# The stage between two attentions: keys by tokens as turned decayed keys, the normed chunk in its last place, another split of the score masks and another order on every engine

## The chip, the cores and the metric

One core of one Trainium2 chip runs the whole kernel. The metric is the device time in microseconds (us). In the rows TensorE is PE (its weight loads PEld), VectorE is DVE, ScalarE is ACT and GpSimd is POOL.

## The reference, cut to what matters

A transformer block over 4 sequences of 1024 tokens, width 128, 16 heads of 8. Layer 0 is softmax attention beside a mixture of experts. Layer 1, on the normed result of layer 0, is decayed linear attention ("retention") beside a feed-forward block with softmax attention of its own. What the changed stage computes:

```
x   = x + attention0(xn) @ Wo + moe0(xn)       # the residual; the two last terms are there already but for @ Wo
xn1 = layernorm(x)                             # the last stage needs it too
q, k, v = xn1 @ W_q.T, xn1 @ W_k.T, xn1 @ W_v.T
y   = (q k^T * decay, causal) @ v / sqrt(8)    # decay = gamma_head ** (i - j)
h   = rms(xn1) * n1_w                          # input of the second softmax attention
q2, k2, v2 = h @ wq.T, h @ wk.T, h @ wv.T      # q2 and k2 then go through an rms per head of 8
```

## The kernel before

The kernel has five stages behind one another: `stage_first`, softmax attention 0, `stage_between`, softmax attention 1, `stage_last`. The change is in `stage_between` and in `BetweenTail`, which does some of the work for its first chunk near the end of attention 0.

`stage_between` works on 8 chunks of 512 tokens (TC = 4 tiles of 128 tokens each), one after another, two chunks to a sequence. Each engine has a list of steps written out by hand, `behind(i, s, nxt)`: it finishes the current chunk and does the first half of the next one (`nxt`) between those steps; `ahead_all` does the first half of chunk 0. An engine takes its steps strictly in that order, so a step that waits holds all that stand behind it. Semaphores count the steps done (the names in `Done`).

The steps of one chunk, with their names and lines:

- **Front half.** `project_outputs` (PE, L1532) multiplies by Wo into bank 1; `residual` (DVE, L1325) adds it to x; `statistics` (DVE, L1333 to L1348), `powers` (POOL, L1171) and `norm` (DVE, L1355, four operations of one tile each) give the normed chunk xn in the room `oT`; `kept` (ACT, L1261) copies it to `xn1_all`. `turn_normed` (PE, L1539) transposes it into bank 0; `normed` and `scaled` (ACT, L1212, L1216) copy it out. `decayed` (PE, L1543) makes q and k with channels on partitions (banks 1 and 0), and `decays` (DVE, L1362) multiplies both by powers of gamma into `rqk`. `tokens` (PE, L1549) makes k and v a second time with tokens on partitions: k into bank 0, which `keys` (DVE, L1377) multiplies by a table `gktok` into `ktok`; v into bank 1, which ACT copies twice (L1229, L1238). `heads_of_q` masks q by head, two heads on ACT (L1223) and two on DVE (L1371).
- **Retention.** `scores` (PE, L1568) fills four banks for each of the four tiles t; of these 16 banks DVE masks two per tile by a multiplication (`mask`, L1384), and ACT copies two per tile (`copy`, L1246), whose upper part POOL then cuts (`cut_above`, L1177). `values` (PE, L1581 and L1585) uses them. `update` (PE, L1557) multiplies `ktok` and `vtok` for the state that DVE carries on (`step_of_state` L1390, `next_state` L1401). `output` (ACT, L1274) and `statistics_of_output` (DVE, L1435) take y.
- **Second attention's input.** `project` (PE, L1596) for each tile into bank 2, read by `projected` (ACT, L1253, L1255); `squared` (ACT, L1265), `sums_of_squares` (DVE, L1407), `means` (L1412), `inverses` (L1416), `root` (ACT, L1269), `scaled_heads` (DVE, L1421). `turn_heads` (PE, L1603) transposes q2, then k2, into the same bank 2; `high_part` (ACT, L1208), `left` (DVE, L1428) and `low_parts` (POOL, L1164, L1166) split each into three bf16 parts, which SyncE stores.

Two more DVE operations for the last sequence of attention 0 stand in two of the chunks: a reciprocal before chunk 1 (L1482) and `last_outputs` before chunk 4 (L748). In this stage PE's order of one chunk is WO, U, F0, S1, F1, V0, F2, S2, F3, V1, S3, turn of the next xn, V2, RQ, RK, V3, KK, TQ, VV, S0, TK, where F is `project`, S `scores`, V `values`, U `update`, KK and VV the two `tokens`, TQ and TK the two `turn_heads`.

## Time and profile before

| what | us |
|---|---|
| median of 3 runs | 1330.65 |
| lowest and highest | 1329.28, 1331.62 |
| the profiled execution's own time | 1331.11 |
| its span | 1329.4 |
| `stage_between` in it, from the first `tokens` to the last operation of POOL | 534.9 to 706.3 |

The span begins with the first instruction and ends with the last; 1.7 us of the execution's own time lie outside it. A busy share of an engine says nothing of a stage: for this change the windows and the timeline of 534.9 to 706.3 us are what is to be read.

### The profile page before, as it was taken

The page shows a single profiled execution, that of the slowest core. Times are in us where ns is not written, and L with a number is a line of the kernel's source. Part 1 is how long each engine was busy: PE and PEld are TensorE (multiplying, and loading weights), DVE is VectorE, ACT ScalarE, POOL GpSimd, SP SyncE. Part 2 cuts the span into 40 slices and gives each one's busy share as a digit, 9 for nine tenths or more (in the row PEclk, how much of TensorE's full clock was granted, in tenths as well). Part 3 has the DMA queues.
Part 4 walks back from the last instruction along what each step waited for, and adds up shares of the span by engine and source line. Part 5 has one row for each costly group of instructions (what it writes and reads, how often), then busy time and mean ns, then how long its engine had stood idle before and what let it go on. Part 6 is the DMA issues. An engine that isn't in the chain of part 4 may idle for free. (4 is left out here: it accounts for less than half of the span.)

```text
span 1329.4 us, 35589 instructions
## 1 busy us (share of the span) xinstructions
PE 1225.3 (92%) x11824; PEld 607.3 (46%) x11836; DVE 1080.0 (81%) x1916; ACT 909.5 (68%) x1928; POOL 329.9 (25%) x478
## 2 busy tenths in 40 slices
PE   3999699999999999999994899999999999999998
PEld 2778233333333332555652333333333334666666
DVE  6787899999999994899987899999999963555454
ACT  2232088888888888777770788988888886444542
POOL 2333021212222223445451122213122231000000
PEclk9999599999999999999995899999999999999999
DMA  5221132333323220022011232323223220000000
GB/s 175 84 83 60 54 104 65 91 93 84 114 78 110 83 91 22 8 87 76 26 49 56 70 110 66 117 66 117 81 84 114 63 60 7 26 9 17 8 9 17
DMA packets 60587, 90.90 MB, mean 68 GB/s; under 512 B 14736, under 2 KB 37456, under 8 KB 60368
## 3 DMA queue, kind: packets, MB, share of 16 engines
q1 hardware_dynamic: 60352, 88.95, 22.1%
q8 instruction: 51, 0.84, 0.3%
q10 hardware_dynamic: 144, 0.79, 0.2%
q14 instruction: 40, 0.33, 0.1%
HBM read 35.66 MB, written 15.73 MB: 39 GB/s over the span
## 5 line engine op out<-in xcount | busy, mean ns | idle before, releaser
L920 ACT ACTIVATE a_prob<-banks 128x512 f32<-128x512 f32 (+2 forms) x1152 | 540.8, 545 | 109.8 <-PE banks L1037 103.2
L958 DVE TENSOR_REDUCE a_mx<-banks 128x2 f32<-128x1024 f32 (+1 forms) x512 | 563.3, 1150 | 7.1 <-PE banks L1016 1.8
L1037 PE MATMUL banks<-qe,ke 64*128 64x512 bf16 (+3 forms) x1536 | 314.4, 330 | 11.0 <-ACT a_prob L920 8.9
L1053 PE MATMUL banks<-a_prob,vst 128*32 128x512 f32 (+3 forms) x3072 | 316.6, 498 | 0.7
L873 POOL TENSOR_SCALAR_AFFINE_SELECT a_prob<-a_prob 128x512 f32<-128x512 f32 x256 | 163.8, 640 | 576.9 <-ACT a_prob L920 548.5
L1016 PE MATMUL banks<-km,qm 64*128 64x512 bf16 (+3 forms) x1536 | 274.5, 343 | 30.8 <-DVE a_mx L958 16.2
L1037 PEld LDWEIGHTS banks<-qe,ke 64*128 64x128 bf16 x1536 | 99.9, 94 | 242.2 <-ACT a_prob L920 181.5
L1016 PEld LDWEIGHTS banks<-km,qm 64*128 64x128 bf16 x1536 | 83.1, 95 | 137.2 <-DVE a_mx L958 92.3
L955 DVE TENSOR_REDUCE a_mx<-banks 128x4 f32<-128x512 f32 (+1 forms) x128 | 119.7, 955 | 16.9 <-PE banks L1021 14.8
L1021 PE MATMUL banks<-ident_bf,late_bf 64*128 64x64 bf16 x2048 | 122.4, 195 | 0.0
L1021 PEld LDWEIGHTS banks<-ident_bf,late_bf 64*128 64x128 bf16 x2048 | 107.0, 98 | 30.3 <-issue 5.6
L917 ACT ACTIVATE a_prob<-banks 128x512 f32<-128x512 f32 (+1 forms) x192 | 90.3, 524 | 21.2 <-PE banks L1037 20.5
L1053 PEld LDWEIGHTS banks<-a_prob,vst 128*32 128x32 f32 x3072 | 66.9, 108 | 79.3 <-issue 60.2
L579 PE MATMUL banks<-weights,p_xw 128*128 128x128 f32 x512 | 69.1, 280 | 4.7 <-DVE p_xw L364 4.4
L2078 PE MATMUL banks<-v_all,weights 128*128 128x512 f32 x144 | 68.4, 603 | 1.7 <-POOLq L1841 1.7
L579 PEld LDWEIGHTS banks<-weights,p_xw 128*128 128x128 f32 x512 | 63.9, 191 | 11.0 <-DVE p_xw L364 9.1
L1989 DVE SCALAR_TENSOR_TENSOR e_a<-e_th,e_a 128x512 f32<-128x512 f32 x16 | 10.3, 688 | 61.9 <-ACT e_a L1886 61.9
L1177 POOL TENSOR_SCALAR_AFFINE_SELECT p_sc<-p_sc 128x512 f32<-128x512 f32 x64 | 41.0, 659 | 78.0 <-ACT p_sc L1246 78.0
L364 DVE TENSOR_TENSOR p_xw<-p_xnT,banks 128x512 f32<-128x512 f32 x64 | 43.3, 685 | 21.0 <-PE banks L574 17.3
L2078 PE MATMUL banks<-e_l,weights 128*128 128x512 f32 x128 | 58.1, 597 | 0.0
L2003 DVE SCALAR_TENSOR_TENSOR e_acc<-banks,e_wts,e_acc 128x96 f32<-128x96 f32 x128 | 31.8, 310 | 21.4 <-PE banks L2097 21.2
L1888 ACT ACTIVATE e_l<-banks 128x512 f32<-128x512 f32 x48 | 27.9, 596 | 30.6 <-PE banks L2078 30.5
(258 smaller groups left out, 1407.2 us busy)
## 6 DMA issues: line engine op xcount, KB each, us to landing
qe<-qm SPq DMA_DIRECT2D x32, 512.0 KB, 3.0
ke<-km SPq DMA_DIRECT2D x32, 512.0 KB, 3.8
qm<-scratch_q SPq DMA_DIRECT2D x192, 64.0 KB, 2.3
km<-scratch_k SPq DMA_DIRECT2D x192, 64.0 KB, 2.3
scratch_q<-p_parts SPq DMA_DIRECT2D x16, 384.0 KB, 2.9
...
ao_all<-oT SPq DMA_DIRECT2D x128, 32.0 KB
...
```

The source lines that it names most:

```text
L364: dve.tensor_tensor(xw[:, e % XR, :], xnT[:, s, :], c.ps[:, bW + e % SPREAD, :], ALU.mult).then_inc(weighted, 1)
L579: ins = pe.matmul(c.ps[:, bO + s, tile(j)], xw[:, e % XR, tile(j)], w_of(c, "f0_e")[:, e * D:(e + 1) * D], start=False, stop=(e == E0 - 1 ...
L873: pool.affine_select(out=blk, in_=blk, compare_op=ALU.is_ge, fill=0.0, base=0, pattern=[[0, G], [1, P]], channel_multiplier=-1).then_inc(m ...
L917: act.activation(prob[:, k % SLOTS, e:G:2, 0:w], c.ps[:, XB + x % XN, 0:2 * w].rearrange("p (r w) -> p r w", r=2), ACT.Exp, scale=DH ** -0 ...
L920: act.activation(prob[:, k % SLOTS, e, 0:w], c.ps[:, XB + x % XN, 0:w], ACT.Exp, scale=DH ** -0.5).then_inc(x_taken, 1)
L955: dve.tensor_reduce(mx[:, s, :, :, cl], c.ps[:, bank:bank + 2, 0:2 * w].rearrange("p a (r w) -> p a r w", r=2), AX_X, ALU.max).then_inc(s_ ...
L958: dve.tensor_reduce(mx[:, s, :, pairs[0], cl], c.ps[:, bank:bank + 2, 0:w], AX_X, ALU.max).then_inc(s_taken, 1)
L1016: ins = pe.matmul(c.ps[:, bank + a, to:to + w], c.qm[rows, s, at + P * qi:at + P * (qi + 1)], c.km[rows, s, at + k0:at + k0 + w], start=Tr ...
L1021: ins = pe.matmul(c.ps[:, bank + a, end:end + ROWS], c.late_bf[rows, P * h:P * (h + 1)], c.ident_bf[rows, rows], start=False, stop=h == 1)
L1037: ins = pe.matmul(c.ps[:, XB + x % XN, first:first + w], ke[rows, s, at + P * j:at + P * (j + 1)], qe[rows, s, at + q0:at + q0 + w], start ...
L1053: ins = pe.matmul(c.ps[32 * hh:32 * hh + 32, OB, q0 - CH * half:q0 - CH * half + w], c.vst[:, s, G * j + hh, :], prob[:, k % SLOTS, hh, 0: ...
L2078: ins = pe.matmul(c.ps[:, u % RB, :], cols, xfT[:, s, :] if src is None else hid[src][:, x, :], start=(x == kh[0]), stop=(x == kh[-1]))
```

## The change

- `tokens(…, 0)`, the second product for k, is dropped. `turn_keys` (PE) transposes the decayed keys in `rqk` instead: four transposes of a 128x128 tile for four products of the same size. As the powers of gamma are in them already, `keys` is a plain copy, and it is now done by ACT; the table `gktok` is gone (64 KB less to load at the start).
- `norm` writes xn straight to `xn1_all`, and `turn_normed` reads it there. ACT's `kept` is gone, and in `BetweenTail` POOL's copy L655. The wait on the moved outputs that stood before that copy is now in ACT's `keys`, since `ktok` lies in the room `oT`.
- Of the 16 score banks of a chunk DVE masks 6 (2, 1, 2, 1 for the four tiles) and not 8. ACT copies 10 and not 8, POOL cuts 10 and not 8.
- The order of every engine's list changes. On PE it becomes WO, F1, S1, F2, V0, F3, S2, turn of the next xn, V1, RQ, S3, RK, V2, TQ, turned keys, V3, TK, VV, S0, F0, U. Against the order before, F0 and U move ahead of WO, the turn and the q and k products move ahead by one or two steps, and TK is no longer between S0 and WO.

The diff, cut to its core:

```diff
+        self.ms_ready, self.r1_ready, self.made, self.decayed = (sem(n) for n in ("ms_ready", "r1_ready", "made", "decayed"))
+        self.xn, self.junk = c.xn1_all[:, 0:TC, :], c.yT_all[:, CH * (NCH - 1):CH * NCH].rearrange("p (t d) -> p t d", d=D)
...
-        pool.wait_ge(self.c.o_moved[0][0], MOVED * (1 + N // 2))
-        pool.tensor_copy(c.p3_xn[:, :, :], self.xn).then_inc(self.xn_kept, 1)
...
         "pe_a": ["WO", "T_XN", "RQ", "RK", "KK", "VV"],
-        "act_a": ["XNT", "HT", "QHEAD", "XN1"],
-        "dve_a": ["X1", "VAR", "XN", "RQ", "RK", "QHEAD", "KTOK"],
+        "act_a": ["XNT", "HT", "QHEAD"],
+        "dve_a": ["X1", "VAR", "XN", "RQ", "RK", "QHEAD"],
         "pool_a": ["RSTD"],
-        "act_v": ["VTOK", "VHEAD"],
-        "pe_b": ["U", "F0", "F1", "F2", "F3", "Y", "TQ", "TK"],
-        "act_b": ["F0", "F1", "F2", "F3", "SQ", "SQRT", "Y", "FQH", "FKH"],
-        "dve_b": ["HS", "QK", "YSTAT", "FQR", "FKR"],
+        "act_v": ["KTOK", "VTOK", "VHEAD"],
+        "pe_b": ["F0", "U", "F1", "F2", "F3", "TQ", "Y", "TK"],
+        "act_b": ["F0", "F1", "F2", "F3", "SQ", "SQRT", "FQH", "FKH", "Y"],
+        "dve_b": ["HS", "QK", "FQR", "FKR", "YSTAT"],
...
     SCORE_BANKS = (4, 5, 7, 3)
-    BY_VECTOR = (2, 2, 2, 2)
...
+            def behind(i, s, nxt):
+                ch = 2 * i + s
                 cut_above(i, s, 0, 2)
                 cut_above(i, s, 0, 3)
-            def behind(i, s, nxt):
-                ch = 2 * i + s
+                if nxt:
+                    powers(*nxt)
+                cut_above(i, s, 1, 1)
                 cut_above(i, s, 1, 2)
                 cut_above(i, s, 1, 3)
-                if nxt:
-                    powers(*nxt)
                 cut_above(i, s, 2, 2)
                 cut_above(i, s, 2, 3)
+                cut_above(i, s, 3, 1)
                 cut_above(i, s, 3, 2)
                 cut_above(i, s, 3, 3)
-                if nxt:
-                    cut_above(*nxt, 0, 2)
-                    cut_above(*nxt, 0, 3)
                 low_parts(ch, 0, "FQR")
                 low_parts(ch, 1, "FKR")
-            in_phases(pool, ahead_all, behind)
+            in_phases(pool, None, behind)
...
+            def keys(i, s):
+                act.wait_ge(done["pe_a"], at("pe_a", 2 * i + s, "KK"))
+                act.wait_ge(c.o_moved[0][0], MOVED * (1 + N // 2))
+                act.activation(ktok[:, :, :], c.ps[:, 0, :].rearrange("p (t d) -> p t d", d=D), ACT.Copy).then_inc(done["act_v"], 1)
...
-            def kept(i, s):
-                act.wait_ge(done["dve_a"], at("dve_a", 2 * i + s, "XN"))
-                act.activation(c.xn1_all[:, bass.ds(TB * i + TC * s, TC), :], xn[:, :, :], ACT.Copy).then_inc(done["act_a"], 1)
...
             def ahead_all(i, s):
                 heads_of_q(i, s, 0)
                 heads_of_q(i, s, 1)
+                keys(i, s)
                 value_tokens(i, s)
                 value_heads(i, s)
+            def behind(i, s, nxt):
+                projected(i, s, 0)
                 copy(i, s, 0, 2)
                 copy(i, s, 0, 3)
-            def behind(i, s, nxt):
-                projected(i, s, 0)
-                kept(i, s)
+                projected(i, s, 1)
+                copy(i, s, 1, 1)
                 copy(i, s, 1, 2)
-                projected(i, s, 1)
+                projected(i, s, 2)
                 copy(i, s, 1, 3)
-                projected(i, s, 2)
+                projected(i, s, 3)
+                squared(i, s)
+                if nxt:
+                    normed(*nxt)
                 copy(i, s, 2, 2)
                 copy(i, s, 2, 3)
-                projected(i, s, 3)
-                squared(i, s)
+                if nxt:
+                    scaled(*nxt)
+                root(i, s)
+                copy(i, s, 3, 1)
                 copy(i, s, 3, 2)
-                if nxt:
-                    normed(*nxt)
-                    scaled(*nxt)
                 copy(i, s, 3, 3)
-                root(i, s)
                 if nxt:
                     heads_of_q(*nxt, 0)
+                high_part(i, s, 0)
+                if nxt:
+                    heads_of_q(*nxt, 1)
+                    keys(*nxt)
+                high_part(i, s, 1)
                 output(i, s)
-                if nxt:
-                    heads_of_q(*nxt, 1)
-                high_part(i, s, 0)
                 if nxt:
                     value_tokens(*nxt)
                     value_heads(*nxt)
-                high_part(i, s, 1)
-                if nxt:
-                    copy(*nxt, 0, 2)
-                    copy(*nxt, 0, 3)
...
                 dve.wait_ge(done["pool_a"], at("pool_a", ch, "RSTD"))
-                dve.wait_ge(done["act_a"], at("act_a", ch - 1, "XN1"))
                 for j in range(TC):
-                    ins = dve.tensor_scalar(xn[:, j, :], c.x_all[:, bass.ds(t0 + j, 1), :], mv[:, j, 0:1],
+                    ins = dve.tensor_scalar(c.xn1_all[:, bass.ds(t0 + j, 1), :], c.x_all[:, bass.ds(t0 + j, 1), :], mv[:, j, 0:1],
                                             c.p3_powers[:, s, 0, j:j + 1], ALU.subtract, ALU.mult)
...
-            def keys(i, s):
-                ch = 2 * i + s
-                dve.wait_ge(done["pe_a"], at("pe_a", ch, "KK"))
-                dve.tensor_tensor(ktok[:, :, :], c.ps[:, 0, :].rearrange("p (t d) -> p t d", d=D), tab(c, "gktok").unsqueeze(1).to_broadcast([P, TC, D]),
-                                  ALU.mult).then_inc(done["dve_a"], 1)
             def mask(i, s, t, g):
...
-                keys(i, s)
                 mask(i, s, 0, 0)
             def behind(i, s, nxt):
                 mask(i, s, 0, 1)
+                step_of_state(i, s)
                 if nxt:
                     residual(*nxt)
-                step_of_state(i, s)
+                next_state(i, s, 0)
+                if nxt:
+                    statistics(*nxt)
+                next_state(i, s, 1)
                 mask(i, s, 1, 0)
-                mask(i, s, 1, 1)
-                next_state(i, s, 0)
-                if nxt:
-                    statistics(*nxt)
+                next_state(i, s, 2)
+                if nxt:
+                    norm(*nxt)
                 mask(i, s, 2, 0)
-                next_state(i, s, 1)
                 mask(i, s, 2, 1)
-                next_state(i, s, 2)
-                if nxt:
-                    norm(*nxt)
                 sums_of_squares(i, s)
                 means(i, s)
+                inverses(i, s)
+                if nxt:
+                    decays(*nxt, 0)
+                scaled_heads(i, s)
+                if nxt:
+                    decays(*nxt, 1)
                 mask(i, s, 3, 0)
-                inverses(i, s)
-                mask(i, s, 3, 1)
-                if nxt:
-                    decays(*nxt, 0)
-                    decays(*nxt, 1)
-                scaled_heads(i, s)
+                left(i, s, 0)
+                next_state(i, s, 3)
                 if nxt:
                     heads_of_q(*nxt)
+                left(i, s, 1)
                 statistics_of_output(i, s)
-                left(i, s, 0)
-                if nxt:
-                    keys(*nxt)
-                next_state(i, s, 3)
                 if nxt:
                     mask(*nxt, 0, 0)
-                left(i, s, 1)
             dve.memset(state[:, 0, 0, :], 0.0).then_inc(chain_b, 1)
             dve.wait_ge(chain_b, 1)
...
                     pe.wait_ge(chain_b, 1 + 5 * (ch - 1) + 1)
-                each("pe_a", lambda j: pe.transpose(c.ps[:, 0, tile(j)], xn[:, j, :], ident))
+                each("pe_a", lambda j: pe.transpose(c.ps[:, 0, tile(j)], c.xn1_all[:, TC * ch + j, :], ident))
...
-                ch = 2 * i + s
-                pe.wait_ge(done["dve_a"], at("dve_a", ch, ("RK", "RQ")[n]))
-                each("pe_a", lambda j: pe.matmul(c.ps[:, n, tile(j)], xnT[:, s, tile(j)], w_of(c, "a1_kv")[:, n * D:(n + 1) * D],
-                                                 start=True, stop=True))
+            def turn_keys(i, s):
+                pe.wait_ge(done["dve_a"], at("dve_a", 2 * i + s, "RK"))
+                each("pe_a", lambda j: pe.transpose(c.ps[:, 0, tile(j)], rqk[:, s, 1, tile(j)], ident))
+            def values_of(i, s):
+                pe.wait_ge(done["dve_a"], at("dve_a", 2 * i + s, "RQ"))
+                each("pe_a", lambda j: pe.matmul(c.ps[:, 1, tile(j)], xnT[:, s, tile(j)], w_of(c, "a1_kv")[:, D:2 * D], start=True, stop=True))
             def update(i, s):
                 ch = 2 * i + s
                 pe.wait_ge(done["act_v"], at("act_v", ch, "VTOK"))
...
             def ahead_all(i, s):
-                tokens(i, s, 0)
-                tokens(i, s, 1)
+                turn_keys(i, s)
+                values_of(i, s)
                 scores(i, s, 0)
+                project(i, s, 0)
+                update(i, s)
             def behind(i, s, nxt):
                 if nxt:
                     project_outputs(*nxt)
-                update(i, s)
-                project(i, s, 0)
+                project(i, s, 1)
                 scores(i, s, 1)
-                project(i, s, 1)
+                project(i, s, 2)
                 values(i, s, 0)
-                project(i, s, 2)
+                project(i, s, 3)
                 scores(i, s, 2)
-                project(i, s, 3)
+                if nxt:
+                    turn_normed(*nxt)
                 values(i, s, 1)
+                if nxt:
+                    decayed(*nxt, 0)
                 scores(i, s, 3)
                 if nxt:
-                    turn_normed(*nxt)
+                    decayed(*nxt, 1)
                 values(i, s, 2)
-                if nxt:
-                    decayed(*nxt, 0)
-                    decayed(*nxt, 1)
+                turn_heads(i, s, 0)
+                if nxt:
+                    turn_keys(*nxt)
                 values(i, s, 3)
-                if nxt:
-                    tokens(*nxt, 0)
-                turn_heads(i, s, 0)
-                if nxt:
-                    tokens(*nxt, 1)
+                turn_heads(i, s, 1)
+                if nxt:
+                    values_of(*nxt)
                     scores(*nxt, 0)
-                turn_heads(i, s, 1)
+                    project(*nxt, 0)
+                    update(*nxt)
...
         c.p3_xnT, c.p3_hT = (c.ke[:, :, :].bitcast(F32)[:, :, CH * k:CH * (k + 1)] for k in range(2))
-        c.p3_xn, c.p3_ktok = (c.oT[:, 0, CH * k:CH * (k + 1)].rearrange("p (t d) -> p t d", d=D) for k in range(2))
```

## Rows read from the trace of the kernel before

**Rows 1.** Windows of the whole core: length, each engine's busy time, granted clock, DMA.
```profile
630.00:650.00 20.00, 19.19 (x224) 11.96 (x216) 18.78 (x43) 15.43 (x32) 8.85 (x12) 1.00 0.08 26
```

**Rows 2.** Timeline of PE, 641.9 to 663.5 us: start, duration, engine, line, out<-in.
```profile
646.27 1.14 PE L1568 MATMUL banks<-p_qhead,qe 32*128 32x512 f32 x8
647.34 0.91 PE L1596 MATMUL banks<-weights,ke 128*128 128x384 f32 x2
648.18 1.08 PE L1581 MATMUL banks<-p_sc,vst 128*32 128x128 f32 x32
...
655.02 0.66 PE L1539 MATMUL banks<-tables,oT 128*128 128x128 f32 x4 [0.28 <-DVE oT L1355]
655.61 1.08 PE L1581 MATMUL banks<-p_sc,vst 128*32 128x128 f32 x32
...
656.95 1.88 PE L1543 MATMUL banks<-ke,weights 128*128 128x512 f32 x4
658.76 1.08 PE L1581 MATMUL banks<-p_sc,vst 128*32 128x128 f32 x32
...
660.09 1.06 PE L1549 MATMUL banks<-weights,ke 128*128 128x128 f32 x8
660.99 0.60 PE L1603 MATMUL banks<-tables,p_qk 128*128 128x128 f32 x4
661.42 1.06 PE L1549 MATMUL banks<-weights,ke 128*128 128x128 f32 x8
662.41 1.14 PE L1568 MATMUL banks<-p_qhead,qe 32*128 32x512 f32 x8
```

**Rows 3.** Timeline of PE, S0 of chunk 0 (window 537 to 541).
```profile
538.21 1.14 PE L1568 MATMUL banks<-p_qhead,qe 32*128 32x512 f32 x8 [1.23 <-issue]
```

**Rows 4.** Timeline of PE, S0 of chunk 7 (window 681 to 706).
```profile
682.69 1.14 PE L1568 MATMUL banks<-p_qhead,qe 32*128 32x512 f32 x8
```

**Rows 5.** Timeline of ACT, the copy that waits for VV.
```profile
662.52 0.60 ACT L1229 ACTIVATE p_vtok<-banks 128x512 f32<-128x512 f32 x1
```

**Rows 6.** Timeline of DVE, 643 to 663 us: steps from the residual on.
```profile
645.89 0.68 DVE L1325 TENSOR_TENSOR x_all<-banks,acc_all 128x512 f32<-128x512 f32 x1
...
648.63 0.34 DVE L1401 SCALAR_TENSOR_TENSOR p_state<-p_state,columns,p_step 128x128 f32<-128x128 f32 x1
648.90 0.86 DVE L1333 BATCH_NORM_STATS2 p_stats<-x_all 128x6 f32<-128x128 f32 x4
...
660.65 0.87 DVE L1371 TENSOR_SCALAR p_qhead<-qe,columns 128x512 f32<-128x512 f32 x2
```

**Rows 7.** Timeline of DVE, the first and the last of four `norm` operations (two windows).
```profile
653.23 0.64 DVE L1355 TENSOR_SCALAR oT<-x_all,p_mv,p_powers 128x128 f32<-128x128 f32 x1
...
654.63 0.33 DVE L1355 TENSOR_SCALAR oT<-x_all,p_mv,p_powers 128x128 f32<-128x128 f32 x1
```

**Rows 8.** Timeline of POOL beside the first `norm` operation: one cut.
```profile
653.15 0.64 POOL L1177 TENSOR_SCALAR_AFFINE_SELECT p_sc<-p_sc 128x512 f32<-128x512 f32 x1
```

**Rows 9.** Timeline of DVE, chunk 4: `last_outputs`, a held `next_state`, start of the statistics.
```profile
623.15 1.66 DVE L748 TENSOR_TENSOR ao_all<-ao_all,weights 128x1024 f32<-128x1024 f32 x1
...
627.83 1.23 DVE L1401 SCALAR_TENSOR_TENSOR p_state<-p_state,columns,p_step 128x128 f32<-128x128 f32 x1
628.99 0.86 DVE L1333 BATCH_NORM_STATS2 p_stats<-x_all 128x6 f32<-128x128 f32 x4
```

**Rows 10.** Timeline of POOL in chunk 4: the split of k2, then `powers`.
```profile
627.06 0.61 POOL L1164 CAST p_parts<-p_rest 128x512 bf16<-128x512 f32 x1
627.75 1.16 POOL L1166 TENSOR_TENSOR p_parts<-p_rest,p_parts 128x512 bf16<-128x512 f32 x1
...
631.27 1.65 POOL L1171 TENSOR_TENSOR p_powers<-p_bases,neghalf 128x8 f32<-128x8 f32 x1 [1.12 <-DVE p_bases L1348]
```

**Rows 11.** Timeline of DVE, chunk 7: the `left` step of k2.
```profile
703.58 0.75 DVE L1428 SCALAR_TENSOR_TENSOR p_rest<-banks,columns,p_parts 128x512 f32<-128x512 f32 x1 [1.39 <-ACT p_parts L1208]
```

**Rows 12.** Timeline of POOL, the last operation of the stage.
```profile
705.19 1.15 POOL L1166 TENSOR_TENSOR p_parts<-p_rest,p_parts 128x512 bf16<-128x512 f32 x1
```

32 lines of the change are left out of this document (14 added, 18 removed).

## The prediction

> **What bounds the kernel now.** I read first the windows of the whole core, to see which engine is full in this stage and at which clock: in 20 us PE is busy 19.19, DVE 18.78, ACT 15.43, POOL 8.85, and the granted clock is 1.00, its upper level (2.4 GHz) [rows 1]. PE is first, DVE close behind. Then the timeline of PE alone, where the distance from one start to the next is the price of a step when nothing holds it [rows 2]: S 1.07 us before F, F 0.84 before V, V 1.34, RQ and RK 1.81 together (0.90 each), a product of four tiles 0.90 (KK, and WO and U are alike), VV 0.99 before S, four transposes 0.43, or 0.59 before V. Almost every step starts at its price behind the one before; the exception is the turn of the next xn, idle 0.28 for DVE's `norm` [rows 2]. So the stage is a queue on PE with one small hole per chunk. A chunk is S0 to S0: 682.69 - 662.41 = 20.28 [rows 2, 4]; the seven from chunk 0 to chunk 7 take 682.69 - 538.21 = 144.48 [rows 3, 4], which is 2.5 more than 7 x 20.28: among it `last_outputs` of 1.66 in chunk 4 [rows 9], the reciprocal and ACT's table loads. The last chunk, from its S0 to the end of POOL, takes 705.19 + 1.15 - 682.69 = 23.65 [rows 4, 12].
>
> **What the change takes off PE.** Four transposes (0.43) for KK (0.90): 0.47 a chunk. With no hole at all the new list would be S0 1.07, F0 0.84, U 0.90, WO 0.90, F1 0.74 before S (my estimate: F before V less 0.10, since such neighbours overlap), S1 1.07, F2 0.84, V0 1.34, F3 0.74, S2 1.07, turn 0.59, V1 1.34, RQ 0.90, S3 1.07, RK 0.90, V2 1.34, TQ 0.43, turned keys 0.59, V3 1.34, TK 0.43, VV 0.99 = 19.43. That would be 0.85 less than 20.28 a chunk. DVE loses `keys` and two masks, three operations of the size of `residual`, 0.68 each [rows 6], some 2 us of 18.8; ACT gets one copy more than it loses two operations of (it loses `kept`, gains `keys` and two score copies); POOL gets two cuts of 0.64 [rows 8]. None of these three is then full, so their loads cost nothing by themselves. Only their order does.
>
> **Where the new order waits.** The turn of the next xn now stands right behind S2. Its chain begins at WO: product ready 1.10 after its start (as VV to ACT's copy, 661.42 to 662.52) [rows 2, 5]; `residual` 0.61 and `next_state` 0.27 to the start of the next operation (0.68 and 0.34 less the overlap of 0.07 that 648.63 to 648.90 shows) [rows 6]; `statistics` to the start of `powers` 2.28 (628.99 to 631.27) [rows 9, 10]; `powers` 1.65 and 0.03 [rows 10]; `norm` to the turn 1.79 (653.23 to 655.02) [rows 2, 7]. In that 1.79 two of the four operations run beside POOL's two cuts; the first takes 0.64 where the last, alone, takes 0.33 [rows 7, 8]: each cut holds one. In the new list three cuts (of t = 1) stand behind `powers`, all with their copies done, so a third operation is held: 0.31 more. Sum 1.10 + 0.61 + 0.27 + 2.28 + 1.68 + 2.10 = 8.04. Between the start of WO and the turn PE has WO, F1, S1, F2, V0, F3, S2 = 0.90 + 0.74 + 1.07 + 0.84 + 1.34 + 0.74 + 1.07 = 6.70. So PE waits 8.04 - 6.70 = 1.34 in each chunk, where it waited 0.28. Period: 19.43 + 1.34 = 20.77, half a microsecond more than 20.28. The gain is eaten by a wait that the new place of the turn makes. The bounds of this term are the third cut holding nothing (20.46), and all of it hidden (19.43).
>
> **The other steps, from this clock** (0 is S0, turn at 2.81 + 8.04 = 10.85): F2 at 5.5 needs ACT's F1, F3 needs F2 behind two copies of t = 1, and both are ready within 0.1; any such delay lies inside the 1.34 anyway. RQ, S3, RK, TQ find their inputs. V3 at 18.0 needs the three cuts of t = 3, whose first stands beside `scaled_heads`. No row shows that pair; it costs between 0 and one cut, 0.64; I take 0.1 on average over a chunk, since the third cut has some 0.5 of slack. VV, S0: below, under the first rival. `keys` on ACT ends 1.5 before U asks for it. The wait on the moved outputs is in ACT's queue ahead of all its later steps, but those outputs left in attention 0, so it is past. `last_outputs` stands ahead of DVE's second mask: the product for `residual` comes at 3.9, DVE would be there at 3.0, so 0.7 of 1.66 shows (before, nearly all), and the reciprocal not at all. ACT's table load at the head of chunks 2 and 4 delays the first cuts into `next_state`: 0.2 each, my estimate, bounds 0 and one cut. BetweenTail's copy L655 and the shorter table lay beside other work: nothing. Sum over seven: 7 x 20.77 + 7 x 0.1 + 0.7 + 0.4 = 147.2, against 144.48: **+2.7**.
>
> **The last chunk** has no next one, so no WO and no turn. F0 and U are done early, the four F come 2 us sooner, no mask stands between `inverses` and `scaled_heads`, and output and its statistics go behind the second `left`. Stepped through with the same prices: F3 at 7.0, `squared` done 9.6, `inverses` done 12.5, `scaled_heads` done 14.1, first `left` 15.6, V3 at 15.95 after its cuts, second `left` at 18.7 (before: 703.58 - 682.69 = 20.89 [rows 4, 11]). Behind it the 2.76 to POOL's end stay (703.58 to 706.34) [rows 11, 12]. So 21.45 for 23.65: **-2.2**, bounds -2.6 (cuts not held) and -1.5 (one more cut held). Sum: **+0.5**. The profiled execution took 1331.11, so it would be 1331.6; the median of the runs shown is 1330.65, 0.46 lower, and there the forecast is **1331.1**.
>
> **Rival 1, slower: the head copies are held by POOL's split of q2.** Now `left` of q2 ends just before DVE's two head copies (0.87 together, one 0.44) [rows 6], and S0 of the next chunk waits for these. POOL starts its cast 0.17 behind `left`, and the subtraction of 1.16 comes 0.69 after the cast's start [rows 10]. That subtraction holds DVE operations of this sort: a `next_state` of 0.34 took 1.23 and ended at 629.06, when the one of POOL from 627.75 was over [rows 9, 10]. From the start L = 18.3 of `left`, the second head copy comes at L + 1.3, the subtraction at L + 1.6, so by my walk it slips in ahead by 0.3. If the cast holds the first copy, it does not: the copies end at L + 2.8 + 0.4 = 21.5, S0 waits 0.75 for them, and the kernel gets slower by 7 x 0.75 = 5.2: 1336.3. It decides at 0.3 us of delay on DVE.
>
> The Trainium skill ("SBUF — State Buffer", section "SBUF: two separate sides") states that VectorE and GpSimd share one pair of ports under an exclusive lock, and that the loser waits for the whole instruction. By that rule a cast holds a head copy as well, which is this rival. The held operations beside the cuts agree with it; no row shows one beside a cast.
>
> **Rival 2, faster: the third cut holds nothing**, nor do those of t = 3. Period 20.46; 7 x 20.46 + 1.1 = 144.3, -0.2; last chunk -2.6: 1327.9. For it: POOL's cuts need their copies in time, and a late F2 on ACT delays the third. Against: DVE's operations were held by every cut beside them [rows 7, 8].
>
> **Rival 3, faster: PE's floor is reached.** 7 x 19.43 + 1.1 = 137.1, -7.4, and -2.2: 1321.1. It needs a chain 1.3 shorter than its own rows give.
>
> **Rival 4: something outside the walk**, the stage's edge or a wait that I passed over, +3 and more (1334).
>
> **How the numbers follow.** A measurement of this kernel can tell 0.2%, 2.7 us, from no change. Forecast 0.47, with its own range of 1328.5 to 1333.5 (each 0.3 a chunk is 2.1); rival 1 0.20; rival 2 0.18, of which 0.13 below the line of 1328.0; rival 3 0.05; rival 4 0.10. Faster: 0.13 + 0.05 and 0.02 of the forecast's tail = 0.2. Slower: 0.20 + 0.10 + 0.02 of the tail = 0.32. Within: 0.48. The range 1327.3 to 1337.0 leaves out rival 3, part of rival 2 and the far end of rival 4.
>
> **What would show it.** In PE's timeline the turn (L1539's successor) should be idle for over 1 us behind `norm`, at some 8.0 behind WO, S0 to S0 should be 20.6 to 20.9, three `norm` operations of four should take 0.6, and S0 should not wait for DVE. The last chunk should take 21.5 from its S0. An idle time ahead of S0, with a head copy of over 1 us beside the split, would be rival 1; a turn that follows S2 at once would be rival 3. The prediction is wrong if steps I took as covered (F2, F3, V3) wait longer than the hole at the turn, or if the last chunk keeps its length.

## The result, and the profile after

The changed kernel takes **1337.91 us** (median of 5 runs, 1335.82 to 1339.64) where the one before took 1330.76 (5 runs beside it, 1329.28 to 1331.62): a ratio of 1.0049, 95% interval 1.0038 to 1.0060. It is slower by 7.2 us. The prediction of 1331.1, no measurable change, was wrong, and so was the far end of its range, 1337.0.

| profiled execution | before | after |
|---|---|---|
| time, us | 1331.11 | 1338.35 |
| span, us | 1329.4 | 1336.6 |
| S0 of chunk 0 at | 538.21 | 538.55 |
| S0 of chunk 0 to S0 of chunk 7 | 144.48 | 152.71 |
| S0 of chunk 7 to the end of POOL in the stage | 23.65 | 22.55 |
| stage ends at | 706.34 | 713.81 |

All of the loss lies in the stage that was changed, whose end comes 7.47 us later; the span grew by 7.2. The stretch from S0 of chunk 0 to S0 of chunk 7 is called the body below. The S0 of the chunks stand at 538.55, 560.26, 581.21, 603.20, 624.15, 648.52, 669.46 and 691.26, so the periods (S0 to S0) are 21.71, 20.95, 21.99, 20.95, **24.37**, 20.94 and 21.80. Odd chunks, even chunks and chunk 4 differ, where the prediction had one period with small extras in chunks 2 and 4. Timeline of PE after the change (start, duration, engine, line, out<-in, idle before it and who ended that), chunks 2 to 5:

```profile
581.21 1.14 PE L1555 MATMUL banks<-p_qhead,qe 32*128 32x512 f32 x8
...
592.29 0.66 PE L1523 MATMUL banks<-tables,acc_all 128*128 128x128 f32 x4 [1.24 <-DVE acc_all L1349]
...
603.20 1.14 PE L1555 MATMUL banks<-p_qhead,qe 32*128 32x512 f32 x8 [0.54 <-issue]
...
614.02 0.66 PE L1523 MATMUL banks<-tables,acc_all 128*128 128x128 f32 x4 [1.34 <-DVE acc_all L1349]
...
624.15 1.14 PE L1555 MATMUL banks<-p_qhead,qe 32*128 32x512 f32 x8
...
636.04 0.66 PE L1523 MATMUL banks<-tables,acc_all 128*128 128x128 f32 x4 [1.88 <-DVE acc_all L1349]
636.62 1.94 PE L1568 MATMUL banks<-p_sc,vst 128*32 128x128 f32 x32
...
648.52 0.71 PE L1555 MATMUL banks<-p_qhead,qe 32*128 32x512 f32 x4 [0.77 <-issue]
...
651.23 1.06 PE L1516 MATMUL banks<-weights,ao_all 128*128 128x128 f32 x8
...
659.34 0.66 PE L1523 MATMUL banks<-tables,acc_all 128*128 128x128 f32 x4 [1.34 <-DVE acc_all L1349]
```

L1555 is S, L1523 the turn, L1568 V, L1516 WO. PE's idle time ahead of the turn is called the hole below. Before, it was 0.28 [rows 2], and S0 followed at once [rows 4]. Now every turn waits, mostly 1.34, which is the forecast hole to the hundredth, and stands 659.34 - 651.23 = 8.11 behind WO, where 8.04 was worked out. Besides, S0 waits 0.54 or 0.77 behind each even chunk, and from the turn to the next S0 it is 10.9 in chunks 0, 2 and 6 against 10.1 in odd ones (603.20 - 592.29 = 10.91, 624.15 - 614.02 = 10.13). The first V of chunk 4 after its turn takes 1.94 for the usual 1.08. The chain's last link, on DVE and POOL in chunk 5, against [rows 7, 8]:

```profile
657.21 2.07 DVE L1349 TENSOR_SCALAR acc_all<-x_all,p_mv,p_powers 128x128 f32<-128x128 f32 x4 [0.67 <-POOL p_powers L1166]
```

```profile
655.51 1.67 POOL L1166 TENSOR_TENSOR p_powers<-p_bases,neghalf 128x8 f32<-128x8 f32 x1 [2.35 <-DVE p_bases L1343]
657.14 1.81 POOL L1172 TENSOR_SCALAR_AFFINE_SELECT p_sc<-p_sc 128x512 f32<-128x512 f32 x3
```

Three cuts beside four `norm` operations of 2.07: three were held.

**Why S0 waits in even chunks.** Timelines of DVE and then of POOL, each first at the end of chunk 4 (its state step is a real one), then at that of chunk 5 (its state is set to zero at a sequence's end):

```profile
645.31 0.75 DVE L1416 SCALAR_TENSOR_TENSOR p_rest<-banks,columns,p_parts 128x512 f32<-128x512 f32 x1 [1.30 <-ACT p_parts L1200]
645.98 0.34 DVE L1389 SCALAR_TENSOR_TENSOR p_state<-p_state,columns,p_step 128x128 f32<-128x128 f32 x1
646.24 2.18 DVE L1365 TENSOR_SCALAR p_qhead<-qe,columns 128x512 f32<-128x512 f32 x2
...
667.84 0.17 DVE L1387 MEMSET p_state<- 128x128 f32 x1
667.92 1.11 DVE L1365 TENSOR_SCALAR p_qhead<-qe,columns 128x512 f32<-128x512 f32 x2
```

```profile
646.23 0.61 POOL L1159 CAST p_parts<-p_rest 128x512 bf16<-128x512 f32 x1 [1.89 <-DVE p_rest L1416]
646.93 1.21 POOL L1161 TENSOR_TENSOR p_parts<-p_rest,p_parts 128x512 bf16<-128x512 f32 x1
...
668.04 0.71 POOL L1159 CAST p_parts<-p_rest 128x512 bf16<-128x512 f32 x1 [1.71 <-DVE p_rest L1416]
668.84 1.21 POOL L1161 TENSOR_TENSOR p_parts<-p_rest,p_parts 128x512 bf16<-128x512 f32 x1
```

Two head copies took 0.87 before [rows 6]. Narrower windows show single ones, the first of chunk 4 and the second of chunk 5:

```profile
646.24 0.89 DVE L1365 TENSOR_SCALAR p_qhead<-qe,columns 128x512 f32<-128x512 f32 x1
...
668.20 0.83 DVE L1365 TENSOR_SCALAR p_qhead<-qe,columns 128x512 f32<-128x512 f32 x1
```

In chunk 4 the copies start 0.01 behind POOL's cast and take 2.18. The first has 0.89, so the cast holds it; the second then meets the subtraction, which ends at 648.14, and ends 0.28 behind it. In chunk 5 they start 0.12 ahead of the cast and take 1.11. The first is free, and the cast is stretched, 0.71 for 0.61; the second is held by that cast and ends 0.28 behind its end (669.03, 668.75), before it can meet the subtraction. What decides is whether a memset (0.17) or a state step (0.34) stands ahead of the copies. That is rival 1, in four chunks of seven.

**Chunk 4.** Windows of the core (length, busy time of PE, PEld, DVE, ACT, POOL, granted clock):

```profile
634.00:636.00 2.00, 0.16 (x4) 0.00 (x0) 2.00 (x5) 0.78 (x1) 1.65 (x3) 1.00 0.00 0
636.00:638.00 2.00, 1.96 (x32) 1.70 (x36) 2.00 (x3) 1.27 (x3) 0.02 (x1) 0.64 0.00 0
638.00:640.00 2.00, 2.00 (x16) 1.03 (x8) 1.61 (x3) 1.98 (x3) 1.20 (x2) 0.50 0.00 0
```

PE was nearly empty in the two microseconds ahead of the turn, and then the granted clock fell to 0.50, its lower level (1.2 GHz). Before, the windows 630 to 640 all show 1.00. The division of the last sequence (`last_outputs`, L743, 1.98 at 625.95) stands on DVE ahead of this chunk's residual.

**Theories going into the experiments.** A: one chain (WO, residual, statistics, powers, norm, turn) sets the hole; a race at the head copies adds to it; chunk 4 adds the division and the half clock. B, the rivals in the expectations: each hole only shows the next bound, and closing it brings no time.

### The profile page after: what moved, and what is told of

It reads as the page before. It is cut to its first block and busy times, and to the rows that moved or that the text cites. A ratio compares the mean times of both kernels' runs of the same rounds, so it can differ in the third digit from the quotient of the medians.

```text
span 1336.6 us, 35567 instructions
## 1 busy us (share of the span) xinstructions
PE 1224.8 (92%) x11792; PEld 605.3 (45%) x11804; DVE 1074.0 (80%) x1892; ACT 913.8 (68%) x1944; POOL 341.6 (26%) x493
## 5 line engine op out<-in xcount | busy, mean ns | idle before, releaser
L1172 POOL TENSOR_SCALAR_AFFINE_SELECT p_sc<-p_sc 128x512 f32<-128x512 f32 x80 | 51.3, 669 | 47.4 <-ACT p_sc L1244 47.4
L364 DVE TENSOR_TENSOR p_xw<-p_xnT,banks 128x512 f32<-128x512 f32 x64 | 43.3, 685 | 21.1 <-PE banks L574 17.4
L1979 DVE SCALAR_TENSOR_TENSOR e_a<-e_th,e_a 128x512 f32<-128x512 f32 x16 | 10.3, 688 | 61.8 <-ACT e_a L1876 61.8
L1993 DVE SCALAR_TENSOR_TENSOR e_acc<-banks,e_wts,e_acc 128x96 f32<-128x96 f32 x128 | 31.7, 311 | 21.7 <-PE banks L2087 21.5
```

## Experiments

Ratios are to the kernel before, run on the same chip beside each; its median was 1331.03 us beside the first four, then 1330.66 (5 to 8), 1330.59 (9 and 10) and 1331.48 (11). The changed kernel (1337.91) was run beside none of them, and these medians lie 0.9 apart, so a difference between an experiment and the changed kernel holds to about 1 us.

**1. Head copies ahead of the state step** (DVE; nothing else).

```diff
                 left(i, s, 0)
-                next_state(i, s, 3)
                 if nxt:
                     heads_of_q(*nxt)
+                next_state(i, s, 3)
                 left(i, s, 1)
```

> The changed kernel with one exchange in DVE's list: the two head copies stand before the last state step and no longer behind it, so they start 0.27 us earlier in chunks with a multiplying state step (0, 2, 4, 6). Theory A (the copies lose a race of a few hundredths of a microsecond against POOL's cast, are then held by cast and subtraction, and S0 waits for them): the copies fall from 2.18 us to about 1.1 in these chunks, S0 no longer waits its 0.5 to 0.8, S0 to S0 is near 20.95 in all regular chunks, the kernel 3 us faster than the changed one, about 1334.8. Theory B (the hold is covered, S0 would wait for something else just as long): no change, 1337 to 1338.5.

1336.28 us (1336.05 to 1337.79, 5 runs), ratio 1.0039 [1.0025, 1.0054]. No S0 waits, and the heads stand first and stretch the cast in all chunks that have a next one, as here (DVE, POOL):

```profile
666.47 1.23 DVE L1365 TENSOR_SCALAR p_qhead<-qe,columns 128x512 f32<-128x512 f32 x2
...
666.73 0.69 POOL L1159 CAST p_parts<-p_rest 128x512 bf16<-128x512 f32 x1 [1.72 <-DVE p_rest L1416]
```

From the turn to the next S0 it is now 10.3 in chunks 0, 2 and 4 and 10.1 in the others. The stage ends at 711.08 in its profile for 713.81, 2.7 us sooner. The medians differ by 1.6 only, where 3 was expected, and the two intervals of the ratio overlap (the changed kernel's is 1.0038 to 1.0060), so the cost of the race is shown by the trace and not by this time.

This profile holds a second thing. In chunk 4 PE is idle as long as in the changed kernel, 1.87 for 1.88, and yet the clock stays at 1.00 (window 636 to 640), and the V behind the turn takes its usual time:

```profile
636.82 0.66 PE L1523 MATMUL banks<-tables,acc_all 128*128 128x128 f32 x4 [1.87 <-DVE acc_all L1349]
637.41 1.08 PE L1568 MATMUL banks<-p_sc,vst 128*32 128x128 f32 x32
```

Instead it fell in chunk 0 (window 540 to 544: 0.57), whose period is 22.72 for 21.71. Chunk 4, with its division and at full clock, takes 22.18 and chunk 2 21.37: the division costs 0.81.

**2. WO ahead of the state product** (on the changed kernel: PE does S0, F0, WO, U; DVE does the residual ahead of `step_of_state` and the statistics ahead of the first `next_state`).

```diff
+                if nxt:
+                    residual(*nxt)
                 step_of_state(i, s)
                 if nxt:
-                    residual(*nxt)
-                next_state(i, s, 0)
-                if nxt:
                     statistics(*nxt)
+                next_state(i, s, 0)
...
                 if nxt:
                     project_outputs(*nxt)
+                update(i, s)
                 project(i, s, 1)
...
                     project(*nxt, 0)
-                    update(*nxt)
```

> The changed kernel with U moved behind WO on PE, so that WO starts 0.89 us earlier, and on DVE residual before the state's product and statistics before next_state 0. Theory A (the turn of the next xn waits for the chain from WO, 8.1 us long; the 1.34 us hole per chunk is that chain): chain starts 0.89 earlier and is 0.27 shorter, the hole shrinks to 0.2 or 0.3, some 1.1 us a chunk over seven chunks, 7 to 8 us faster than the changed kernel, 1330 to 1331. Theory B (behind the hole the next limit is near: F2 and F3 from ACT, cuts of t=1, head copies): the hole shrinks but other waits grow, less than 3 us gained, 1335 or more.

1333.86 us (1332.52 to 1335.41, 10 runs), ratio 1.0022 [1.0012, 1.0032]: faster than the changed kernel by 4, but the hole shrank only to 1.05 (0.69 in chunk 2), where 0.2 to 0.3 was expected. The turn now came 655.78 - 647.08 = 8.70 behind WO, 0.6 later than before the edit, since `step_of_state`, which waits for U, was still inside the chain:

```profile
648.17 0.69 DVE L1320 TENSOR_TENSOR x_all<-banks,acc_all 128x512 f32<-128x512 f32 x1 [0.49 <-PE banks L1516]
...
649.07 0.69 DVE L1378 TENSOR_TENSOR p_step<-banks,tables 128x512 f32<-128x512 f32 x1 [0.20 <-PE banks L1544]
...
649.67 0.86 DVE L1328 BATCH_NORM_STATS2 p_stats<-x_all 128x6 f32<-128x128 f32 x4
```

**3. The kernel before, with only the keys' product replaced by four transposes**; DVE copies them without the table.

```diff
+                if n == 0:
+                    each("pe_a", lambda j: pe.transpose(c.ps[:, 0, tile(j)], rqk[:, s, 1, tile(j)], ident))
+                    return
...
-                dve.tensor_tensor(ktok[:, :, :], c.ps[:, 0, :].rearrange("p (t d) -> p t d", d=D), tab(c, "gktok").unsqueeze(1).to_broadcast([P, TC, D]),
-                                  ALU.mult).then_inc(done["dve_a"], 1)
+                dve.tensor_copy(ktok[:, :, :], c.ps[:, 0, :].rearrange("p (t d) -> p t d", d=D)).then_inc(done["dve_a"], 1)
```

> The kernel before with one part of the change alone: the product for keys by tokens is four transposes of the decayed keys, copied by DVE; all orders and the split of the masks are as before. Theory A (the stage before is PE's queue): 0.47 us a chunk over 7 or 8 chunks, 3.3 to 3.8 us faster than before, about 1327. Theory B (DVE, 94 per cent busy, bounds the stage as much as PE): under 1 us gained, 1330 to 1331.

1330.66 us (1328.69 to 1331.97, 10 runs), ratio 0.9997 [0.9987, 1.0006]: no change. S0 of chunk 0 to S0 of chunk 7 is 143.34 for 144.48, 0.16 a chunk and not 0.47. Timelines of PE and DVE in this kernel, to be laid beside [rows 2]:

```profile
659.09 0.60 PE L1549 MATMUL banks<-tables,qe 128*128 128x128 f32 x4
659.80 0.66 PE L1605 MATMUL banks<-tables,p_qk 128*128 128x128 f32 x4
660.30 1.06 PE L1551 MATMUL banks<-weights,ke 128*128 128x128 f32 x8
661.29 1.14 PE L1570 MATMUL banks<-p_qhead,qe 32*128 32x512 f32 x8
...
658.54 1.21 DVE L1420 TENSOR_TENSOR p_qk<-p_qk,p_hr 128x1024 f32<-128x1024 f32 x1
```

From the four transposes to TQ it is 0.71, and from there to VV 0.50: 1.21 for the pair, where KK and TQ took 0.90 + 0.43 = 1.33. The 0.71 is not their price. TQ needs `scaled_heads` (L1420), which ended at 659.75, 0.05 ahead of TQ's start; the transposes ahead of it had all started by 659.42. So PE came early and waited for DVE, which took back some 0.3 of the 0.47. And in the last chunk of this profile the clock fell (window 697 to 701: 0.57), so that the stage ended at 706.41 for 706.34, with nothing left of the gain. The measured time is theory B's, and DVE was the bound at this place.

**4. Experiments 1 and 2 together**, the heads even ahead of the first `left`.

```diff
                 mask(i, s, 3, 0)
-                left(i, s, 0)
-                next_state(i, s, 3)
                 if nxt:
                     heads_of_q(*nxt)
+                left(i, s, 0)
+                next_state(i, s, 3)
                 left(i, s, 1)
```

> The edit of the WO order together with the head copies moved ahead of the left step of q2 (where DVE idles 1.3 us for ACT), well clear of POOL's cast. Theory A: both waits go, S0 to S0 near 19.7 to 20.0, and the short fall of the clock in chunk 4 with them; about 10 us faster than the changed kernel, 1326 to 1328, below both kernels. Theory B (cuts of t=3, F3 and ACT's queue take the place): 1330 or more.

1333.93 us (1329.52 to 1336.20, 10 runs), ratio 1.0013 [1.0001, 1.0024]. This is theory B's time, and no gain over experiment 2. The heads take 1.23 throughout, no S0 waits, the turn is idle 1.05 in most chunks, and the periods are 20.61 to 20.95 but for chunk 4 (21.97): the body takes 146.56 for 148.80 in experiment 2, but the last chunk, where the clock fell (from 701.5 us on), 23.22 for 21.66. Its runs spread over 6.7 us, and their mean granted clock with them: 1329.52 and 1330.16 at 0.975, 1336.20 at 0.968.

**5. Statistics straight behind the residual**, on top of 4.

```diff
                 if nxt:
                     residual(*nxt)
-                step_of_state(i, s)
-                if nxt:
                     statistics(*nxt)
+                step_of_state(i, s)
                 next_state(i, s, 0)
```

> The changed kernel with the head copies ahead of the remaining piece, WO ahead of the state product, and now also the statistics straight behind the residual, ahead of the step of the state. In the run with both moves (e4_both) the turn stood idle for 1.05 us because the step of the state (0.69 us at 605.59, which waited 0.20 for the state product) lay inside the chain: residual 604.69 to turn 612.31 is 7.6 us. Theory A (the chain WO to turn sets the period through the hole on TensorE): without that step the chain is 7.6 - 0.9 = 6.7 us, the turn stands 0.15 to 0.4 us idle, a regular period is 20.87 - 0.85 = 20.0 us, the stage ends near 703 (before 706.3) and the time is 1328 to 1329. Rival B (something else than that chain holds TensorE, or POOL's cuts are next): the hole moves to a wait for cuts or for the state, periods stay above 20.6 and the time at 1332 to 1334.

1330.63 us (1329.35 to 1332.52, 11 runs), ratio 1.0002 [0.9993, 1.0011]: level with the kernel before, 7.3 us better than the changed one. Chunks 3, 5 and 6 take 20.22 to 20.27, with the turn idle 0.67; chunks 0 to 2 take 20.46 to 20.87, and chunk 4, where the clock fell, 23.17. From residual to turn it is 610.16 - 602.92 = 7.24 for 7.62 in experiment 4: a gain of 0.4 where 0.9 was expected. The statistics do start 0.67 earlier, but DVE is then late for `norm`: `powers` are done at 606.06 + 1.64 = 607.70, and DVE is still at a mask and at a state step that a cut holds:

```profile
607.27 0.68 DVE L1372 TENSOR_TENSOR p_sc<-banks,tables 128x512 f32<-128x512 f32 x1
...
607.88 0.55 DVE L1389 SCALAR_TENSOR_TENSOR p_state<-p_state,columns,p_step 128x128 f32<-128x128 f32 x1
...
608.35 1.75 DVE L1349 TENSOR_SCALAR acc_all<-x_all,p_mv,p_powers 128x128 f32<-128x128 f32 x4
```

Theory A's 20.0 and 1328 to 1329 were missed, and so was rival B's 1332 to 1334; the direction held.

**6. The turn one step later** (on experiment 1): PE does V1 ahead of the turn; ACT's `normed` moves behind its two copies of t = 2.

```diff
                 scores(i, s, 2)
+                values(i, s, 1)
                 if nxt:
                     turn_normed(*nxt)
-                values(i, s, 1)
-                if nxt:
-                    decayed(*nxt, 0)
                 scores(i, s, 3)
                 if nxt:
+                    decayed(*nxt, 0)
                     decayed(*nxt, 1)
```

> The changed kernel with the head copies ahead of the last state step (as e1_heads_first, 1336.28 us) and, with WO left where the change has it, the turn of the normed chunk one step later on TensorE: behind V1 instead of ahead of it; ScalarE copies the turned chunk behind its copies of t = 2. Theory A (the hole ahead of the turn is 1.34 us, and V1 with 1.34 us can lie in it): the turn never waits over 0.1 us, the period falls from 21.1 to 19.8 to 20.1 us, the time to 1327 to 1330. Rival B (the chain goes on behind the turn: copy, decay product, decays, turned keys): the wait comes back at the decay products or at S0 of the next chunk with 0.5 to 1.3 us, the period is 20.5 to 21.1, the time 1332 to 1336.

1335.47 us (1335.08 to 1336.50, 5 runs), ratio 1.0040 [1.0026, 1.0053]. Theory A missed. Rival B's time held, but not its place: no turn waited, nor did the decay products or S0. V1 ahead of the turn waited 1.00 to 1.63 for a cut, V3 another 0.50, and the periods stayed at 21.1 to 21.5 (22.25 in chunk 4). POOL and PE of this kernel:

```profile
652.62 1.66 POOL L1166 TENSOR_TENSOR p_powers<-p_bases,neghalf 128x8 f32<-128x8 f32 x1 [2.35 <-DVE p_bases L1342]
654.24 1.81 POOL L1172 TENSOR_SCALAR_AFFINE_SELECT p_sc<-p_sc 128x512 f32<-128x512 f32 x3
```

```profile
656.20 1.08 PE L1567 MATMUL banks<-p_sc,vst 128*32 128x128 f32 x32 [1.10 <-POOL p_sc L1172]
657.21 0.49 PE L1571 MATMUL banks<-qe,p_state 128*128 128x128 f32 x2
657.53 0.60 PE L1522 MATMUL banks<-tables,acc_all 128*128 128x128 f32 x4
```

The chain has a second end: the residual's `powers` stand ahead of the cuts of t = 1 in POOL's queue, and V1 needs these. In the changed kernel that end was hidden: cuts done at 657.14 + 1.81 = 658.95, `norm` at 657.21 + 2.07 = 659.28. Moving the turn could not help.

**7. Eight masks on DVE again**, on the changed kernel (two cuts of a step on POOL, not three).

```diff
-    BY_VECTOR = (2, 1, 2, 1)
+    BY_VECTOR = (2, 2, 2, 2)
...
                 mask(i, s, 1, 0)
+                mask(i, s, 1, 1)
...
                 mask(i, s, 3, 0)
+                mask(i, s, 3, 1)
```

> The changed kernel with VectorE masking 8 of the 16 scores again (two of each step), so that ScalarE copies and POOL cuts two of a step and not three. Theory A (the third cut holds the norm, 2.07 us for the four beside three cuts, and costs 0.31 us of the chain): four norm operations take 1.75 us or less, the hole ahead of the turn is 1.0 us; but the two masks of 0.64 us more lie on VectorE, one of them behind the norm, where it doesn't reach the chain. Odd periods 20.65 against 20.95; the time 1335.5 to 1337. Rival B (VectorE is the bound): two more masks lengthen each period by up to 1.3 us, the time is over 1340. Rival C (third cut doesn't matter): no change, 1337.9.

1332.24 us (1330.87 to 1336.09, 11 runs), ratio 1.0014 [1.0005, 1.0023]: **5.7 us faster than the changed kernel**, more than any theory gave, from an edit that puts 1.3 us a chunk more on DVE (and takes two copies a chunk off ACT). The four `norm` operations take 1.74 for 2.07, as forecast, and the hole is 0.93 for 1.34:

```profile
611.24 1.22 POOL L1172 TENSOR_SCALAR_AFFINE_SELECT p_sc<-p_sc 128x512 f32<-128x512 f32 x2
...
611.31 1.74 DVE L1345 TENSOR_SCALAR acc_all<-x_all,p_mv,p_powers 128x128 f32<-128x128 f32 x4
...
613.10 0.66 PE L1521 MATMUL banks<-tables,acc_all 128*128 128x128 f32 x4 [0.93 <-DVE acc_all L1345]
```

The stage ends at 708.89 for 713.81. Of these 4.9 us, five periods give 0.33 each, one 0.03, chunk 4 24.37 - 22.47 = 1.90, and the last chunk 22.55 - 21.11 = 1.44; the start is 0.1 later. About half of it is not the edit's as far as is shown: the clock fell twice in the stage in the changed kernel's profile and not in this one, which is worth 1.6 in chunk 4 and 0.9 in the last chunk (worked out below). Whether the smaller holes kept the clock up stays open. What the edit itself gives by these profiles is then 0.33 in six chunks and some 0.5 in the last, where V3 waits 0.54 for a mask and no longer 1.11 for a cut: 2.5 us.

**8. The division in chunk 4 cut to 16 of its 1024 columns** (on the changed kernel; the rest of that sequence stays undivided).

```diff
-                scale_sequence(dve, c, B - 1).then_inc(c.divided[0], 1)
+                col = c.ao_all[:, bass.ds(T * (B - 1), 16)]
+                dve.tensor_tensor(col, col, c.sums[:, 0:16], ALU.mult).then_inc(c.divided[0], 1)
```

> The changed kernel with the division of the last sequence of the first attention (VectorE, 1.98 us at 625.95 in chunk 4) cut to 16 of its 512 columns, so that part of that sequence stays undivided; nothing else is changed. Theory A (the long period of chunk 4, 24.37 against 21.8 to 22.0 us for other even ones, comes from this operation on VectorE ahead of the residual and from the fall of the granted clock to 0.50 for 3.4 us at 636.6, which follows TensorE's idle 1.88 us at 634.16): the period of chunk 4 is 21.8 to 22.0, no stretch at half clock inside the stage, the stage ends 2.4 us earlier and the time is 1335.5. Rival B (the fall of the clock comes anyway, by the stage's many holes): the clock falls somewhere in the stage all the same and the time is 1337 to 1338.

1334.86 us (1334.25 to 1338.66, 5 runs), ratio 1.0040 [1.0026, 1.0054]: 3.0 us faster than the changed kernel. The periods are 21.71, 20.93, 21.99, 20.93, **21.99**, 20.93 and 21.80: six as they were, chunk 4 like other even ones. Windows of this kernel:

```profile
630.00:636.00 6.00, 4.77 (x62) 2.48 (x65) 5.18 (x17) 4.17 (x9) 3.45 (x4) 1.00 0.00 0
636.00:642.00 6.00, 6.00 (x82) 3.33 (x75) 5.62 (x8) 5.59 (x10) 3.02 (x5) 1.00 0.01 3
```

There is no fall of the clock in the stage. The operation itself (128x16 in this trace, 128x1024 in the others, so the forecast's 512 is wrong) became only 1.04 shorter, 0.94 for 1.98, the period 2.38. With the division left in and the clock whole, chunk 4 takes 0.81 more than chunk 2 in experiments 1 (22.18, 21.37), 7 (22.47, 21.66) and 11 (21.89, 21.08). So of the 2.38 the division is 0.8, and the rest, 1.6, is the half clock.

**9. Experiments 5 and 7 together**, of which this is DVE's order:

```diff
                 if nxt:
                     residual(*nxt)
                     statistics(*nxt)
                 step_of_state(i, s)
                 next_state(i, s, 0)
                 next_state(i, s, 1)
                 mask(i, s, 1, 0)
+                mask(i, s, 1, 1)
                 next_state(i, s, 2)
```

> The kernel of e5_chain_first with VectorE masking two scores of every step, as in e7_mask_eight. In e5_chain_first the chain from the residual (602.92) to the turn (610.16) was 7.24 us and the turn stood idle for 0.67; the wait ahead of V3 of the last chunk, 1.10 us for the third cut of t = 3, was gone in e7_mask_eight. Theory A (third cut is a cost of its own on POOL, that adds to the rest): the turn idles 0.3 us, regular periods are 19.9 us against 20.27, the last chunk is 1.1 us shorter, the stage ends near 703 and the time is 1327 to 1328, faster than before. Rival B (two more masks make VectorE, then busy for 19.1 of 19.9 us, the bound): periods stay at 20.3 or more with waits for masked scores or heads, the time is 1330 to 1332.

**1328.64 us** (1326.67 to 1330.04, 12 runs), ratio 0.9984 [0.9976, 0.9993]: faster than both kernels. The turn is idle 0.35 as forecast, and the last chunk takes 703.98 - 682.88 = 21.10 for 22.98 in experiment 5, whose clock fell there as well. But chunks 3, 5 and 6 stayed at 20.25 to 20.27, as rival B said: half of the theory held. S2 now waits 0.19 for a mask in them. The time is 0.6 above the forecast.

**10. Experiment 9 with the turn of 6:**

```diff
                 scores(i, s, 2)
+                values(i, s, 1)
                 if nxt:
                     turn_normed(*nxt)
-                values(i, s, 1)
```

> As e9_chain_mask8, and the turn behind V1 instead of ahead of it, as in e6_turn_late. In e6_turn_late the turn didn't wait any more, but V1 waited 1.10 us, since POOL's powers of the same chain (1.66 us, 652.62 to 654.28) stand ahead of the cuts of t = 1 that V1 needs. Theory A (it is one chain with two ends, residual to powers to cuts to V1 and residual to powers to norm to turn): with the chain started 1.3 us earlier and a third cut less on POOL, neither end waits over 0.1 us, the period comes down to TensorE's own 19.6 us and the time to 1325 to 1327. Rival B (the later turn moves the wait behind it, to the decay products or S0): the same as e9_chain_mask8 or up to 2 us over it.

1329.72 us (1328.31 to 1330.89, 12 runs), ratio 0.9991 [0.9982, 0.9999]: rival B's time, 1.1 over experiment 9. The turn never waits, nor V1; the wait has gone to V3, for a mask on DVE, in every chunk (and 0.19 or more to S2 in most):

```profile
617.23 1.08 PE L1564 MATMUL banks<-p_sc,vst 128*32 128x128 f32 x32 [0.54 <-DVE p_sc L1367]
```

So DVE's order is next in line, at a period of 20.4, and PE's own 19.6 stays out of reach of these edits.

**11. Experiments 1 and 7 together**: two local edits of the changed kernel.

```diff
-    BY_VECTOR = (2, 1, 2, 1)
+    BY_VECTOR = (2, 2, 2, 2)
...
                 left(i, s, 0)
-                next_state(i, s, 3)
                 if nxt:
                     heads_of_q(*nxt)
+                next_state(i, s, 3)
```

> The changed kernel with two local edits, the head copies ahead of the last state step (e1_heads_first, -1.6 us alone) and two masks of every step on VectorE (e7_mask_eight, -5.7 us alone); WO and the statistics stay where the change has them. Theory A (both costs are in the stage's periods and add up): the 0.5 us wait ahead of S0 in even chunks is gone, the hole ahead of the turn stays at 0.93 us, periods are 20.6 to 20.7 us throughout and the time is 1330 to 1331, that of before. Rival B (VectorE, with eight masks, is late with what the moved copies push back: the last state step, the remaining piece, the first mask of the next chunk): waits for masked scores of 0.3 to 0.5 us appear instead and the time stays at 1332 to 1333.

1331.19 us (1330.53 to 1333.29, 11 runs), ratio 1.0002 [0.9993, 1.0011]. No S0 waits, and the hole is 0.93, as theory A had it. The periods are 20.62 to 21.08 but for chunk 4 (21.89), above its 20.6 to 20.7, with waits of 0.30 to 0.70 for masks ahead of S2 of chunks 1, 3 and 4, which rival B had. With these two edits the new list is as fast as the old one, not faster: the body takes 147.00 for 144.48 before, and the last chunk 21.42 for 23.65. The hole is then still 0.93 for 0.28, so the two edits make up for the loss without taking away every part of it.

## Why the prediction was wrong, point by point

- **The hole at the turn: right.** 8.11 for 8.04, idle 1.34 for 1.34, third cut holding a third `norm` operation. Experiment 7 took that cut away: `norm` shrank by 0.33, where 0.31 was put. So the forecast wait was there and was sized right; the loss came on top of it.
- **PE's own list: 0.18 too short.** A period of 20.95 less 1.34 is 19.61, where the prices gave 19.43. The prediction took RQ and RK at 0.90 each, half of what the pair cost side by side. Taken apart by S3 they cost 662.21 - 661.26 = 0.95 and 664.34 - 663.28 = 1.06 to the next start, 0.2 more; other differences are smaller and cancel. Times 7, with the 0.1 a chunk already put in, this is +0.6. RQ and RK of chunk 5's list:

```profile
661.26 1.02 PE L1527 MATMUL banks<-ke,weights 128*128 128x512 f32 x2
...
663.28 1.12 PE L1527 MATMUL banks<-ke,weights 128*128 128x512 f32 x2
```

- **The step that failed most: "by my walk it slips in ahead by 0.3".** From the start L of `left`, the first head copy was to be free and the second to start at L + 1.3, with POOL's subtraction at L + 1.6. In chunk 4 L is 645.31; the first copy started at L + 0.93, 0.01 behind the cast, and was held to L + 1.8; the subtraction came at L + 1.62. I had written that the second copy does not slip in if the cast holds the first, had no row for that pair, and took the free side. My own rows put the cast at 0.75 + 0.17 = 0.92 and the first copy at 0.68 + 0.27 = 0.95, so the cast was first by the forecast's own prices, and the 0.3 of margin held only if a cast holds nothing. The cost is the 10.90 from turn to S0 in even chunks less the 10.13 in odd ones, 0.77 in each of four: +3.1 us. Rival 1 put it at 0.75 a chunk in seven chunks, which is 5.2; it had the size right and came in four, since in the other three the memset let the first copy start ahead of the cast.
- **Chunk 4: 0.7 put for the division, 2.4 measured** (24.37 less the 21.99 of experiment 8), so +1.7. The division itself cost 0.8, as good as forecast, though it grew to 1.98. The other 1.6 is PE at half clock behind the turn, in this profile. The prediction read a granted clock of 1.00 and took it for a constant of the stage, though its own forecast more than quadrupled PE's idle time per chunk; no step of the sum carried a price for the clock.
- **The table loads: 0.4 put, some 0.55 seen.** ACT's load of 1.28 at the head of chunks 2 and 4 stands ahead of its copies; S1 waits 0.15 for one there. Chunk 2 takes 21.99 against 21.71 of chunk 0, and chunk 4 of experiment 8 21.99 as well: 0.28 each, +0.15. These four terms give 0.6 + 3.1 + 1.7 + 0.15 = 5.5, with 0.1 more in chunk 6; the body came out at +8.23 for +2.7, a difference of 5.5.
- **The last chunk: -1.1 for -2.2.** In experiment 8, whose clock was whole there, it took 710.39 - 688.74 = 21.65, against 21.45 forecast. In the changed kernel the clock fell while V3 ran: V3 1.24 + 0.80 and TK 1.06, for 1.08 + 0.49 and 0.60 in experiment 8. The walk was right and the clock cost 0.9. The wait of V3 for three cuts of 2.28, put at 0.1 on average, is 1.11 here; it was inside the walk's 15.95 (16.21 measured).
- **Start of the stage +0.34** and all behind it -0.27: not in the sum, and they cancel.

At half clock the profiled execution thus spent 1.6 + 0.9 = 2.5 of its 7.2 us. The fastest execution of the changed kernel, with the highest mean clock (0.974), took 1335.82, still 5.1 above the kernel before: the head copies, the hole and PE's list are the larger part, and the clock alone doesn't make the prediction wrong.

The Trainium skill ("SBUF — State Buffer", section "SBUF: two separate sides") states that, of GpSimd and those VectorE operations that use the shared ports, the one that starts first has them for its whole instruction. The excerpts of chunks 4 and 5 agree in both directions: a copy that started 0.01 behind the cast took 0.89, and a cast that started 0.12 behind the first copy took 0.71 for 0.61.

**What stays open.** Why the clock falls in one run and not in another. In experiment 5 it fell at 632 us (window 630 to 636: 0.72) with the turn idle 1.02; in experiment 2 it didn't inside the stage with a hole of 1.48, nor in chunk 4 of experiment 1 with 1.87. So the hole does not suffice for the fall, and experiment 8, which had neither, does not show that the one makes the other. Each kernel has one profile, so how often the clock falls in which stage isn't known, and how much of the differences of 1 to 3 us between medians of experiments 1, 2, 4, 7 and 8 is due to it stays open too.
